# Norm statistics moved into the combine stage, expert weights laid out by expert, and 31 tiles' normalisation moved into the first expert group

## Chip, core and metric

The kernel runs on one core of a Trainium2 chip. The metric is the device time of one execution in microseconds (us); lower is better. The core has five engines that run their own instruction queues and wait for each other by semaphores: TensorE (PE), VectorE (DVE), ScalarE (ACT), GpSimd (POOL) and SyncE (SP, which only starts transfers).

## What is computed

One layer over N = 6250 nodes with D = 256 features and 200,000 edges sorted by their target, in float32:

```python
xn = _layernorm(x)
x = x + gnn(xn, src, dst) + mix(xn)          # graph convolution + linear attention
x = x + ffn(_layernorm(x))                   # 8 experts, all applied, router softmax
# end of gnn: h is the convolution's output (6250 x 256)
mean = sum(h) / n;  hc = h - gn_mean_scale * mean
var  = sum(hc * hc) / n
out  = relu(gn_weight * hc * rsqrt(var + EPS) + gn_bias)
# ffn, for each expert e
h = relu(bn1(x @ W1[e] + b1[e]));  h = relu(bn2(h @ W2[e] + b2[e]))
y = y + w[e] * (h @ Wo[e] + bo[e])
```

The statistics `mean` and `var` run over all nodes, so no node can be normalised before the convolution of the last is done.

## The kernel before

Nodes lie in 49 tiles of 128 rows (the last has 106). The program has four stages.

1. Preparation, and then the gather over all edges in 98 windows of 16, where POOL fetches a row per partition and step, ACT weights it and DVE runs the segmented maximum and sums. It ends near 2077 us.
2. Combine (`combine` on DVE, `add_up` on PE, `spread`, `hand_own` and `h_out` on ACT): for each tile POOL fetches the finished sums, DVE forms products, PE adds them up while it transposes them, and ACT copies the result h into `HT` (features on partitions) and sums it per feature into `hsum`.
3. The head, between combine and experts. DVE makes the mean from `hsum`; ACT squares all of `HT` shifted by that mean, with sums in `vsum`; DVE makes the scale `g_A` and shift `g_B`. Then each chunk of four tiles goes ACT (`norm_chunk`, relu of scale and shift, into `hr`), PE (`turn_chunk`, transposes back to nodes on partitions), DVE (`add_chunk`, adds it to X). In between, the first three tiles get their second layer norm (`front`, `front_root`, `front_turn`, `front_out`). The weights of the experts were loaded in six transfers that start when combine ends. ACT rounds each of the three weight tensors (`upper`, 4096 columns each) over what was `HT`, and the rest after rounding is subtracted by POOL for the first tensor and by DVE for the other two.
4. The experts: 13 groups of tiles, three tiles in the first (group 0, 384 columns) and four in most others. For each expert `e` PE runs layer 1 of expert e+1 (`layer(0, ...)`, 12 matmuls), layer 2 of expert e (`layer(1, ...)`, 12 matmuls) and layer 3 of expert e-1 (`layer3`, 18 matmuls). ACT evacuates layers 1 and 2 (`evac`), DVE splits each into rounded part and rest (`split`, a cast and a subtraction) and adds the weighted layer 3 to X (`add_half`). Only one buffer holds each layer's split. So the split for layer 2's input waits until layer 2 of the expert before is done, and the split for layer 3's input until layer 3 of the expert before is done. The same loop also carries the router's softmax and the next group's layer norm, in steps called by `between` on DVE.

Every engine's order is written out by hand, and nothing is reordered. The waits that bear on the change:

```python
                    v.wait_ge(layer3_made, g * (2 * ROUNDS) + ((e - 1 if e else -2) * 2 + 2 + L3_START))   # split(1, ...)
            pe.wait_ge(branch_added, NT + BO_START)      # all 49 tiles added before the first expert
```

## Time and profile before

| | |
|---|---|
| median of 3 runs | 3221.36 us (3220.51 to 3223.12) |
| the profiled execution | 3220.38 us, its span 3218.6 us |
| busy in the span | PE 1434.7, DVE 2121.0, ACT 1517.2, POOL 1676.0 us |
| chain that ended last, by engine | PE 31%, POOL 27%, issue 17%, DMA 13%, ACT 5%, DVE 5% |

Times in the profile count from the span's start. The execution is 1.8 us longer than its span. The chain is followed back from the last instruction, at each step to what released it; "issue" is time in which an engine waited for nothing that the profile shows. An engine's busy time is an average over stages with different limits, so a stage is read by its own window. A bracket at the end of a timeline row gives the idle time of the engine ahead of the row and what ended it.

### The profile page before, as it was taken

How to read it: one execution, taken by the hardware profiler on the slowest of the kernel's cores; microseconds unless marked ns; L12 is line 12 of the kernel's file. 1: busy time of each engine (PE TensorE's matmuls, PEld its weight loads, DVE VectorE, ACT ScalarE, POOL GpSimd, SP SyncE). 2: the span in 40 equal slices, each digit the busy share in tenths (PEclk: the TensorE clock that was granted, in tenths of full speed). 3: DMA queues.
4: the chain of work that ended last, by engine and by line, in shares of the span. 5: the costliest groups of instructions: out<-in, count | busy, mean ns of one | idle time of the engine just before them, and what ended most of it. 6: DMA issues, size and time to landing. Idle time of an engine off the chain costs nothing.

```text
span 3218.6 us, 42466 instructions
## 1 busy us (share of the span) xinstructions
PE 1434.7 (45%) x7699; PEld 1189.4 (37%) x7699; DVE 2121.0 (66%) x5289; ACT 1517.2 (47%) x4761; POOL 1676.0 (52%) x1739
## 2 busy tenths in 40 slices
PE   5211111222222222222200000078599999999998
PEld 4111111111111111111100000067498888888898
DVE  6565555655555577777755555499677777767776
ACT  3344444444444477666644444433644443333343
POOL 6577777777777777777777777677100000000000
PEclk9555555555555555555555555599899999999999
DMA  7566666666666666666666666533200000000000
GB/s 212 166 231 225 227 222 230 220 231 224 223 224 223 220 225 223 223 223 224 217 212 216 214 212 213 188 62 57 82 6 7 8 8 8 8 8 7 14 8 10
DMA packets 177263, 479.76 MB, mean 149 GB/s; under 512 B 42481, under 2 KB 99899, under 8 KB 152073
## 3 DMA queue, kind: packets, MB, share of 16 engines
q1 hardware_dynamic: 112136, 358.07, 29.2%
q0 software_dynamic: 61536, 119.51, 15.9%
q10 hardware_dynamic: 3488, 0.86, 0.1%
q8 instruction: 58, 0.95, 0.1%
q14 instruction: 45, 0.36, 0.0%
HBM read 153.67 MB, written 324.64 MB: 149 GB/s over the span
## 4 chain that ended last, share of the span: by engine, by line
PE 31%; POOL 27%; issue 17%; DMA 13%; ACT 5%; DVE 5%; POOLq 0%; DVEq 0%; ACTq 0%; SPq 0%
POOL R L575 25%; PE bank L1086 17%; DMA R<-scratch_table,iw 12%; PE bank L1102 9%; PE bank L1037 3%; DVE AUX L1516 3%; ACT bank L678 2%; POOL R L556 1%; ACT bank L677 1%; DVE R L1384 1%; PE bank L1111 1%; DVE R L1381 0%; DMA scratch_table<-TB 0%; ACT L677 0%; ACT TB L777 0%
## 5 line engine op out<-in xcount | busy, mean ns | idle before, releaser
L575 POOL DMA_INDIRECT R<-scratch_table,iw x1568 | 1481.8, 945 | 477.8 <-issue 445.3
L1381 DVE SCALAR_TENSOR_TENSOR R<-R,AUX,bank 128x128 f32<-128x128 f32 x1568 | 538.5, 343 | 746.5 <-ACT bank L678 725.1
L677 ACT ACTIVATE bank<-R 128x128 f32<-128x128 f32 x1568 | 425.9, 272 | 849.7 <-DMA R<-scratch_table,iw 844.8
L1384 DVE SCALAR_TENSOR_TENSOR R<-R,AUX,bank 128x256 f32<-128x256 f32 x1568 | 743.9, 474 | 0.2 <-issue 0.2
L678 ACT ACTIVATE bank<-R 128x128 f32<-128x128 f32 x1568 | 552.3, 352 | 0.0
L938 PE MATMUL bank<-AUX 128*128 128x224 f32 (+2 forms) x588 | 234.2, 562 | 623.3 <-DVE CB L1399 385.4
L801 ACT ACTIVATE TB<-bank,bnb,bns 128x512 f32<-128x512 f32 (+1 forms) x416 | 289.3, 749 | 411.7 <-PE bank L1086 406.0
L938 PEld LDWEIGHTS bank<-AUX 128*128 128x128 f32 x588 | 160.8, 328 | 682.6 <-issue 435.3
L1647 DVE CAST TB_rounded<-TB 128x1024 fp32r<-128x1024 f32 (+1 forms) x208 | 138.0, 663 | 228.6 <-PE bank L1086 142.1
L1102 PE MATMUL bank<-R_rounded,TB_rounded 128*128 128x256 f32 x1568 | 268.8, 283 | 3.2 <-DVE X L1661 3.2
L1649 DVE TENSOR_TENSOR TB_rounded<-TB,TB_rounded 128x1024 fp32r<-128x1024 f32 (+1 forms) x208 | 242.1, 1164 | 7.1
L1086 PE MATMUL bank<-CB_rounded,R_rounded 128*128 128x512 f32 (+1 forms) x832 | 236.7, 386 | 7.1 <-issue 3.5
L1086 PE MATMUL bank<-TB_rounded,R_rounded 128*128 128x512 f32 (+1 forms) x832 | 234.3, 383 | 0.5 <-issue 0.5
L1102 PEld LDWEIGHTS bank<-R_rounded,TB_rounded 128*128 128x128 f32 x1568 | 224.1, 189 | 8.6 <-DVE TB_rounded L1649 3.7
L1022 PE MATMUL bank<-ident,R 128*128 128x128 f32 x3 | 0.9, 429 | 465.1 <-DVE R L1384 465.1
L965 PE MATMUL bank<-AUX 128*128 128x129 f32 (+1 forms) x98 | 38.9, 499 | 356.9 <-ACT AUX L693 356.9
L1022 PEld LDWEIGHTS bank<-ident,R 128*128 128x128 f32 x3 | 0.5, 211 | 465.8 <-DVE R L1381 465.8
L1037 PE MATMUL bank<-ident,AUX 128*128 128x128 f32 x1176 | 151.8, 280 | 45.1 <-DVE AUX L1516 42.2
L1661 DVE SCALAR_TENSOR_TENSOR X<-bank,wsm,X 128x256 f32<-128x256 f32 (+1 forms) x392 | 166.0, 477 | 6.5 <-DVE wsm L1627 3.6
L1516 DVE TENSOR_TENSOR AUX<-bank,AUX 128x1024 f32<-128x1024 f32 x147 | 170.1, 1208 | 0.0
L965 PEld LDWEIGHTS bank<-AUX 128*128 128x128 f32 (+1 forms) x98 | 24.4, 309 | 391.1 <-ACT AUX L693 381.5
L1086 PEld LDWEIGHTS bank<-TB_rounded,R_rounded 128*128 128x128 f32 x832 | 152.3, 188 | 26.2 <-issue 0.5
(289 smaller groups left out, 2382.7 us busy)
## 6 DMA issues: line engine op xcount, KB each, us to landing
scratch_sums<-R SPq DMA_DIRECT2D x196, 1024.0 KB, 5.3
scratch_maxes<-R SPq DMA_DIRECT2D x196, 512.0 KB, 2.9
R<-scratch_table,iw POOLq DMA_INDIRECT x1568, 2.6
AUX<-scratch_xt SPq DMA_DIRECT2D x147, 128.0 KB
scratch_xt<-AUX SPq DMA_DIRECT2D x49, 128.0 KB
X<-in_x SPq DMA_DIRECT2D x3, 2048.0 KB, 18.1
out_y<-X SPq DMA_DIRECT2D x10, 512.0 KB
AUX<-in_L_ffn_W SPq DMA_DIRECT2D x4, 1024.0 KB, 9.2
```

What stands on the lines that cost most here:

```text
L575: pool.indirect_dma_start(out=ring[:, u, 0:RW], out_offset=None, in_=tbl[:, :], in_offset=bass.IndirectOffsetOnAxis(ap=iw[:, u:u + 1], axi ...
L677: act.activation(pair[u % PR][:, 0:BF], ring[:, u, 0:BF], ACT.Copy)
L678: act.activation(pair[u % PR][:, BF:2 * BF], ring[:, u, 0:BF], ACT.Copy, scale=ring[:, u, BF:BF + 1]).then_inc(row_weighted, 1)
L801: act.activation(hf[:, l, m * w:(m + 1) * w], bank[2 * l + m][:, 0:w], ACT.Relu, bias=bias, scale=scale).then_inc(sh, 1)
L938: mm = pe.matmul(bank[to + h][:, 0:c1 - c0], xl[:, h, k, :], wc[:, k, c0:c1], start=(k == 0), stop=(k == KD - 1))
L1037: mm = pe.matmul(bank[1 + b][:, f * P:(f + 1) * P], prod[:, b, k, f * P:(f + 1) * P], ident[:, :], start=(k == 0), stop=(k == KC - 1), is_ ...
L1086: mm = pe.matmul(bank[2 * l + m][:, 0:w], EWP[l][wp][:, e, k, m * P:(m + 1) * P], rhs[:, xp, k * w:(k + 1) * w], start=(wp == 0 and xp == ...
L1102: mm = pe.matmul(bank[4 + p][:, (s - s0) * D:(s - s0 + 1) * D], hid[1][:, xp, k * w + s * P:k * w + (s + 1) * P], EWP[2][wp][:, e, k, :], ...
L1381: v.scalar_tensor_tensor(out=stm[:, u, :], in0=stm[:, pv, :], scalar=neg[:, bass.ds(w * U + u, 1)], in1=pair[u % PR][:, 0:BF], op0=ALU.add ...
L1384: v.scalar_tensor_tensor(out=sts[:, u, :].rearrange("p (a b) -> p a b", a=2), in0=sts[:, pv, :].rearrange("p (a b) -> p a b", a=2), scalar ...
L1516: v.tensor_tensor(prod[:, b, k0:k0 + BASES, :].rearrange("p k (h f) -> p k h f", h=HEADS), bcast(c[:, k0:k0 + BASES, :].unsqueeze(3), [P, ...
L1649: v.tensor_tensor(hid[l][:, 1, 0:KD * w], hf[:, l, 0:KD * w], as_f32(hid[l][:, 0, 0:KD * w]), ALU.subtract).then_inc(hidden_lower_made[l], 1)
```

## The change

- The squares are taken in the combine stage. After each tile's `h_out`, ACT squares the tile before it around that tile's own mean (`squares`, two instructions of 128 columns, into a free PSUM bank). After the last tile DVE merges the 49 tiles' sums and means into the variance in 16 small instructions; the pass of ten instructions over `HT` is gone.
- The weights are laid out by expert (W1, W2 and Wo of an expert side by side, 1536 columns) and loaded by expert, 24 transfers of 256 KB. Experts 0 and 1 are loaded as soon as the gather is over, and `got` and `prod` lie behind them; the others are loaded when combine ends. `upper` rounds one expert at a time, and POOL subtracts all of them, in six instructions of 256 columns per expert. DVE subtracts none.
- The tiles are normalised in 25 pairs (`norm_pair`, `turn_pair`, `add_pair`). Nine pairs (18 tiles) are added ahead of the experts, and a tenth is normalised by ACT. The other 16 are turned and added inside group 0, three per expert, all through the one PSUM bank 6: a pair's transposes wait until the pair before has been added.
- In group 0, layer 1 of expert e waits for that expert's rest from POOL. The root in the first layer norm is taken by ACT's Sqrt and DVE's reciprocal, where there were two functions with a table load each.

```diff
+        EWN = 3 * KD * D
+        o = 2 * EWN
+        got = AUX[:, o:o + GR * ST].rearrange("p (u f) -> p u f", f=ST)
...
+        EW, EWH, EWL = [[t[:, e * EWN:(e + 1) * EWN] for e in range(EX)] for t in (AUX, R1H, AUXH)]
+        EWP = [t[:, 0:EX * EWN].rearrange("p (e l k n) -> p e l k n", e=EX, l=3, k=KD) for t in (R1H, AUXH)]
+        EWT = EWN // D
...
+        HS = 4
+        hr = CB[:, HB:HB + HS * KD * 2 * P].rearrange("p (b k n) -> p b k n", b=HS, k=KD)
...
+            def load_expert(e):
+                if e >= 3:
+                    sp.wait_ge(experts_loaded[e % 3], 48 * (e // 3))
+                for l, name in enumerate(("L0_ffn_W1", "L0_ffn_W2", "L0_ffn_Wo")):
+                    sp.dma_start(EW[e].rearrange("p (l k n) -> p l k n", l=3, k=KD)[:, l, :, :],
+                                 a[name][e, :, :].rearrange("(k p) n -> p k n", p=P)).then_inc(experts_loaded[e % 3], 16)
+            sp.wait_ge(indices_copied, 2 * WIN + 2)
+            sp.wait_ge(carries_scanned, AGGS)
+            for e in range(2):
+                load_expert(e)
...
             sp.wait_ge(h_summed, done(NT - 1))
...
+            for e in range(2, EX):
+                load_expert(e)
...
+            for e in range(EX):
+                pool.wait_ge(weights_upper_made, e + 1)
+                for n in range(EWT):
+                    t = pool.tensor_tensor(EWL[e][:, n * D:(n + 1) * D], EW[e][:, n * D:(n + 1) * D], as_f32(EWH[e][:, n * D:(n + 1) * D]), ALU.subtract)
+                t.then_inc(weights_lower_made, 1)
...
+            def squares(n, w=P):
+                act.wait_ge(h_copied, done(n))
+                for k in range(KD):
+                    i = n * KD + k
+                    if i >= 4:
+                        act.wait_ge(squares_summed, i - 3)
+                    act.activation(bank[0][:, i % 4 * P:i % 4 * P + w], HT[:, n, k, 0:w], ACT.Square, scale=-float(w), bias=hsum[:, k, n:n + 1],
+                                   accum_out=vsum[:, k, n:n + 1]).then_inc(squares_summed, 1)
...
+                    squares(n - 1)
+            squares(NT - 1, LAST)
             act.wait_ge(norm_parts_made, 1)
...
+            act.activation(g_r, g_v, ACT.Sqrt).then_inc(norm_root_made, 1)
+            def norm_pair(j):
+                tiles, w = (2, P) if j < PAIRS else (1, LAST)
+                if j >= HS:
+                    act.wait_ge(chunk_turned, j - HS + 1)
                 for k in range(KD):
...
+                    m = act.activation(hr[:, j % HS, k, 0:tiles * w].rearrange("p (i m) -> p i m", m=w), HT[:, 2 * j:2 * j + tiles, k, 0:w],
                                        ACT.Relu, scale=g_A[:, k:k + 1], bias=g_B[:, k:k + 1])
                 m.then_inc(chunk_normed, 1)
...
+                if isinstance(G, int) and G == 0:
+                    act.sem_inc(front_log_made, 1)
+                    act.activation(ln[:, 1, 0:ng], ln[:, 0, 0:ng], ACT.Sqrt).then_inc(front_root_made, 1)
+                    return
...
+                opening = isinstance(g, int) and g == 0
                 for e in range(EX):
                     if e == 6 and w_next:
                         front_out(g + 1, 1 - gb, 1, w_next)
+                    if opening and e + 2 < EX:
+                        upper(e + 2)
                     if e + 1 < EX:
                         evac(0, g, e + 1, w, (e + 1) * KD)
                     elif w_next:
                         evac(0, g + 1, 0, w_next, 0)
+                    if opening and EARLY + 1 + 3 * e < PAIRS_OF_TILES:
+                        norm_pair(EARLY + 1 + 3 * e)
                     evac(1, g, e, w, e * KD)
+                    if opening:
+                        for j in range(EARLY + 2 + 3 * e, min(EARLY + 4 + 3 * e, PAIRS_OF_TILES)):
+                            norm_pair(j)
...
+            def upper(e):
+                act.wait_ge(experts_loaded[e % 3], 48 * (e // 3 + 1))
+                act.wait_ge(chunk_normed, (e + 1) * EWT // 2)
+                act.activation(EWH[e], EW[e], ACT.Copy).then_inc(weights_upper_made, 1)
+            act.wait_ge(norm_parts_made, 2)
+            for j in range(3):
+                norm_pair(j)
+            upper(0)
             front_root(0, EDGE // P)
...
+            for j in range(3, 6):
+                norm_pair(j)
             upper(1)
...
+            for p in range(2):
+                front_out(0, 0, p, EDGE)
+            for j in range(6, EARLY + 1):
+                norm_pair(j)
...
+            def turn_pair(j):
+                tiles, w = (2, P) if j < PAIRS else (1, LAST)
+                to = bank[4 + j % 2 if j < EARLY else 6]
+                pe.wait_ge(chunk_normed, j + 1)
+                if j >= 2:
+                    pe.wait_ge(branch_added, j - 1 if j <= EARLY else j)
+                for t in range(tiles):
+                    for k in range(KD):
+                        mm = pe.transpose(to[0:w, t * D + k * P:t * D + (k + 1) * P], hr[:, j % HS, k, t * w:(t + 1) * w], ident[:, :])
+                mm.then_inc(chunk_turned, 1)
...
+                elif isinstance(G, int) and G == 1:
+                    pe.wait_ge(branch_added, PAIRS_OF_TILES)
...
+                if l == 0 and isinstance(g, int) and g == 0:
+                    pe.wait_ge(weights_lower_made, e + 1)
...
+                if isinstance(g, int) and g == 0 and e == 0:
+                    pe.wait_ge(branch_added, EARLY)
...
+                    pairs = range(EARLY + 3 * e, min(EARLY + 3 * e + 3, PAIRS_OF_TILES)) if isinstance(g, int) and g == 0 else ()
...
+                    for j in pairs[0:1]:
+                        turn_pair(j)
                     layer(1, g, e, gb, w)
+                    for j in pairs[1:2]:
+                        turn_pair(j)
...
+                    for j in pairs[2:3]:
+                        turn_pair(j)
...
+            for j in range(5):
+                turn_pair(j)
+            for p in range(2):
+                front_turn(0, p, EDGE)
+            for j in range(5, EARLY):
+                turn_pair(j)
...
+            ch.mark(v.tensor_tensor(dev[:, :, :], hsum[:, :, :], bcast(per_node.unsqueeze(1), all_tiles), ALU.mult))
+            ch(v.tensor_reduce(g_t, hsum[:, :, :], AX.X, ALU.add))
...
+            v.wait_ge(squares_summed, KD * NT)
+            ch(v.tensor_tensor(vsum[:, :, :], vsum[:, :, :], bcast(per_node2.unsqueeze(1), all_tiles), ALU.mult))
+            ch(v.tensor_tensor(vsum[:, :, :], vsum[:, :, :], dev[:, :, :], ALU.add))
+            ch(v.tensor_reduce(g_t, vsum[:, :, :], AX.X, ALU.add))
+            v.scalar_tensor_tensor(out=g_v, in0=g_t, scalar=1.0 / N, in1=g_q, op0=ALU.mult, op1=ALU.add).then_inc(norm_parts_made, 1)
...
+            def add_pair(j):
+                tiles, w = (2, P) if j < PAIRS else (1, LAST)
+                x1 = X3[0:w, 2 * j:2 * j + tiles, :].rearrange("p i f -> p (i f)")
+                v.wait_ge(chunk_turned, j + 1)
+                v.tensor_tensor(x1, x1, bank[4 + j % 2 if j < EARLY else 6][0:w, 0:tiles * D], ALU.add).then_inc(branch_added, 1)
+            def front(G, step, gb, w=GN, pairs_ready=PAIRS_OF_TILES):
...
+                    pairs = range(EARLY + 3 * e, min(EARLY + 3 * e + 3, PAIRS_OF_TILES)) if opening else ()
...
+                            front(g + 1, (e, place), 1 - gb, w_next, EARLY if opening else PAIRS_OF_TILES)
...
                     between(-1)
+                    for j in pairs[0:1]:
+                        add_pair(j)
...
                     between(0)
+                    for j in pairs[1:2]:
+                        add_pair(j)
                     split(1, g, e, w)
...
+                    for j in pairs[2:3]:
+                        add_pair(j)
...
+                    for j in pairs[2:3]:
+                        add_pair(j)
+            add_pair(0)
+            add_pair(1)
             for e in range(2, 6):
                 for place in range(5 if e == 5 else 6):
...
+                    front(0, (e, place), 0, EDGE, 2)
+                if e == 3:
+                    add_pair(2)
+            add_pair(3)
+            add_pair(4)
             front(0, (5, 5), 0, EDGE)
             front(0, (6, -1), 0, EDGE)
...
+            for j in range(5, EARLY):
+                add_pair(j)
```

The change is written in another order of code, so here is what stands on each engine. On PE, in group 0 around layers 2 and 3 of expert 2 and 1. `TB` and `CB` name the hidden and input buffers, L1086 (L1112 after) is `layer`, L1121 (L1147) transposes the router's weights, L1102 (L1128) is `layer3`. Before:

```order
L1086 MATMUL bank<-CB_rounded,R_rounded 128x384 x4
L1086 MATMUL bank<-TB_rounded,R_rounded 128x384 x2
L1086 MATMUL bank<-TB_rounded,AUX_rounded 128x384 x2
L1086 MATMUL bank<-TB_rounded,R_rounded 128x384 x2
L1086 MATMUL bank<-TB_rounded,AUX_rounded 128x384 x2
L1086 MATMUL bank<-TB_rounded,R_rounded 128x384 x4
L1121 MATMUL bank<-ident,wsm 8x128 x3
```

And after, where L1078 is `turn_pair`:

```order
L1112 MATMUL bank<-CB_rounded,R_rounded 128x384 x4
L1078 MATMUL bank<-ident,CB 128x128 x4
L1112 MATMUL bank<-TB_rounded,R_rounded 128x384 x2
L1112 MATMUL bank<-TB_rounded,AUX_rounded 128x384 x2
L1112 MATMUL bank<-TB_rounded,R_rounded 128x384 x2
L1112 MATMUL bank<-TB_rounded,AUX_rounded 128x384 x2
L1112 MATMUL bank<-TB_rounded,R_rounded 128x384 x4
L1078 MATMUL bank<-ident,CB 128x128 x4
L1147 MATMUL bank<-ident,wsm 8x128 x3
```

Four transposes now stand between layer 1 and layer 2 of an expert's round, and four behind layer 2; four more stand behind layer 3.

On DVE, the same round. L1647 and L1649 (after: L1689 and L1691) are the two instructions of a `split`, L1661 (L1703) is `add_half`, L1573 (L1613) the statistics of the next group's tiles. Before:

```order
L1647 CAST TB_rounded<-TB 128x768
L1649 TENSOR_TENSOR TB_rounded<-TB,TB_rounded 128x768
L1647 CAST TB_rounded<-TB 128x768
L1649 TENSOR_TENSOR TB_rounded<-TB,TB_rounded 128x768
L1661 SCALAR_TENSOR_TENSOR X<-bank,wsm,X 128x256 x2
L1573 BN_STATS bn<-X 128x6 x2
L1661 SCALAR_TENSOR_TENSOR X<-bank,wsm,X 128x256
L1573 BN_STATS bn<-X 128x6 x2
```

And after, where L1587 is `add_pair`:

```order
L1587 TENSOR_TENSOR X<-X,bank 128x512 x2
L1689 CAST TB_rounded<-TB 128x768
L1691 TENSOR_TENSOR TB_rounded<-TB,TB_rounded 128x768
L1587 TENSOR_TENSOR X<-X,bank 128x512
L1689 CAST TB_rounded<-TB 128x768
L1691 TENSOR_TENSOR TB_rounded<-TB,TB_rounded 128x768
L1703 SCALAR_TENSOR_TENSOR X<-bank,wsm,X 128x256 x2
L1613 BN_STATS bn<-X 128x6 x2
L1703 SCALAR_TENSOR_TENSOR X<-bank,wsm,X 128x256
L1613 BN_STATS bn<-X 128x6 x2
L1587 TENSOR_TENSOR X<-X,bank 128x512 x2
```

A pair is added ahead of the round's first split (the second of the "x2" at the top), one between the splits, and the third (the first of the "x2" at the bottom) behind everything else of the round.

On ACT, in the head, from the end of the statistics to the first evacuation. L787 (after: L805) normalises, L813 (L835) copies the first group's input, L845 (L875) is `upper`. Before, without the loop that follows:

```order
L787 ACTIVATE TB<-R,gst 128x512 x6
L806 ACT_TABLE_LOAD
L806 ACTIVATE ln<-ln 128x3
L808 ACT_TABLE_LOAD
L808 ACTIVATE ln<-ln 128x3
L787 ACTIVATE TB<-R,gst 128x512 x2
L813 ACTIVATE CB_rounded<-bank 128x2x256
L813 ACTIVATE CB_rounded<-bank 128x2x128
L845 ACTIVATE R_rounded<-AUX 128x4096
```

And after, up to the first evacuation (L819):

```order
L805 ACTIVATE CB<-R,gst 128x256 x6
L875 ACTIVATE R_rounded<-AUX 128x1536
L826 ACTIVATE ln<-ln 128x3
L805 ACTIVATE CB<-R,gst 128x256 x6
L875 ACTIVATE R_rounded<-AUX 128x1536
L835 ACTIVATE CB_rounded<-bank 128x2x256
L835 ACTIVATE CB_rounded<-bank 128x2x128
L805 ACTIVATE CB<-R,gst 128x256 x8
L819 ACTIVATE TB<-bank,bnb,bns 128x384 x2
```

Ahead of the first evacuation stand 20 normalising instructions of 256 columns and two roundings, where there were 24 of 512, two of 106 and three roundings.

## Rows read from the trace of the kernel before

**Rows 1.** Windows: stretch, its us, then busy us per engine, PE clock, DMA

```profile
2150.00:2200.00 50.00, 42.48 (x336) 35.83 (x335) 50.00 (x57) 19.38 (x98) 37.55 (x30) 1.00 0.38 60
```

**Rows 2.** Chain of waits, end of combine: start us, us, what

```profile
2277.01 0.60 ACT R L741 x4
...
2278.50 13.31 ACT TB L777 x20
```

**Rows 3.** Timeline of DVE and ACT, the statistics and the first normalisation

```profile
2277.63 0.26 DVE L1526 TENSOR_REDUCE gst<-hsum 128x2 f32<-128x98 f32 x1 [2.68 <-ACT R L741]
2277.92 0.16 DVE L1527 SCALAR_TENSOR_TENSOR gst<-gst,gpar 128x2 f32<-128x2 f32 x1
...
2294.05 2.93 ACT L787 ACTIVATE TB<-R,gst 128x512 f32<-128x512 f32 x4 [1.61 <-DVE gst L1538]
```

**Rows 4.** Groups of instructions by form: count, busy us, mean ns, idle before

```profile
L705 ACT ACTIVATE X<-X,TABS 128x256 f32<-128x256 f32 x1 | 0.6, 584 | 0.0
L845 ACT ACTIVATE R_rounded<-AUX 128x4096 fp32r<-128x4096 f32 x3 | 10.7, 3609 | 0.0
L606 POOL TENSOR_TENSOR AUX_rounded<-AUX,R_rounded 128x4096 fp32r<-128x4096 f32 x1 | 8.9, 8904 | 52.3 <-ACT R_rounded L845 52.3
```

**Rows 5.** Timeline of the head, from the input copies to the first layer

```profile
2307.85 0.87 ACT L813 ACTIVATE CB_rounded<-bank 128x512 fp32r<-128x512 f32 x2 [4.25 <-PE bank L1067]
...
2322.47 1.26 PE L1051 MATMUL bank<-ident,TB 128*128 128x128 f32 x8 [0.30 <-DVE X L1547]
...
2323.28 1.29 DVE L1547 TENSOR_TENSOR X<-X,bank 128x512 f32 x2 [0.27 <-PE bank L1051]
...
2328.14 0.62 PE L1086 MATMUL bank<-CB_rounded,R_rounded 128*128 128x384 f32 x2 [0.51 <-DVE X L1547]
```

**Rows 6.** Timeline, group 0: PE and DVE after the first layer

```profile
2329.70 8.76 DVE L1712 TENSOR_TENSOR AUX_rounded<-AUX,R_rounded 128x4096 fp32r<-128x4096 f32 x2 [1.62 <-ACT R_rounded L845]
...
2333.88 0.83 PE L1086 MATMUL bank<-CB_rounded,R_rounded 128*128 128x384 f32 x2 [3.04 <-ACT TB L801]
```

**Rows 7.** Chain of waits in group 0, from expert 3 to 5

```profile
2354.38 4.19 PE bank L1086 x24
...
2360.70 4.19 PE bank L1086 x24
...
2374.06 0.44 PE bank L1067 x4
```

**Rows 8.** Timeline of group 0: layer 3, split, add_half, statistics, router parts

```profile
2350.43 1.27 DVE L1661 SCALAR_TENSOR_TENSOR X<-bank,wsm,X 128x256 f32<-128x256 f32 x3 [0.19 <-DVE wsm L1627]
...
2352.00 0.48 PE L1102 MATMUL bank<-R_rounded,TB_rounded 128*128 128x256 f32 x2
...
2354.55 0.56 DVE L1647 CAST TB_rounded<-TB 128x768 fp32r<-128x768 f32 x1 [0.91 <-PE bank L1102]
...
2355.15 0.96 DVE L1649 TENSOR_TENSOR TB_rounded<-TB,TB_rounded 128x768 fp32r<-128x768 f32 x1
...
2357.86 0.74 DVE L1573 BATCH_NORM_STATS2 bn<-X 128x6 f32<-128x256 f32 x2
...
2363.32 0.55 DVE L1631 TENSOR_TENSOR TABS_rounded<-bank,TABS_rounded 8x384 fp32r<-8x384 f32 x1
...
2364.85 0.48 DVE L1661 SCALAR_TENSOR_TENSOR X<-bank,wsm,X 128x256 f32<-128x256 f32 x1
```

**Rows 9.** Windows of a few us, columns as in rows 1

```profile
2285.00:2289.00 4.00, 0.00 (x0) 0.00 (x0) 0.00 (x0) 4.00 (x5) 0.00 (x0) 0.50 1.09 348
...
2320.00:2324.00 4.00, 3.13 (x21) 2.05 (x20) 3.29 (x6) 3.89 (x7) 1.21 (x1) 1.00 0.00 0
...
2334.00:2336.00 2.00, 2.00 (x7) 2.00 (x8) 2.00 (x2) 0.29 (x1) 0.00 (x0) 0.51 0.03 8
```

**Rows 10.** Chain of waits, end of the gather

```profile
2077.80 4.62 DMA scratch_sums<-R
...
2084.68 2.79 DMA R<-scratch_sums,fidx
```

More of the change, by code:

```diff
@@ L57 @@
 UNITS = 2 * PASS
-VCH = 12
-CH = 4
-NCH = NT // CH
-BO_START = 4
+PAIRS_OF_TILES = PAIRS + 1
+EARLY = 9
 GT = 4
@@ L1519, in combine @@
                                     ALU.mult).then_inc(products_made, 1)
+            for to, value, last in ((per_node, 1.0 / P, 1.0 / LAST), (per_node2, 1.0 / P ** 2, 1.0 / LAST ** 2), (nodes_in, float(P), float(LAST))):
+                v.memset(to[:, 0:NT - 1], value)
+                ch.mark(v.memset(to[:, NT - 1:NT], last))
             for n in range(NT):
                 combine(n)
+            all_tiles = [P, KD, NT]
             v.wait_ge(h_copied, done(NT - 1))
-            ch(v.tensor_reduce(g_m, hsum[:, :, :], AX.X, ALU.add))
@@ L1667, in group @@
             def group(g, gb, w, w_before, w_next):
+                opening = isinstance(g, int) and g == 0
                 for e in range(EX):
+                    pairs = range(EARLY + 3 * e, min(EARLY + 3 * e + 3, PAIRS_OF_TILES)) if opening else ()
                     def between(place):
```

138 lines of the change are left out of this document (31 added, 107 removed).

## The prediction, made before the changed kernel ran

> **What bounds the kernel now.** I read the windows by stage first, then the chain of waits, then the timeline of the two places where the chain changes engine. In combine DVE is busy for all of the 50 us shown and ACT for 19.4 [rows 1], so DVE sets that stage's pace and ACT has 60% free. Then comes the head: ACT's ten squaring instructions hold everyone for 13.3 us [rows 2], the first normalisation starts at 2294.05 [rows 3], the first layer at 2328.14 [rows 5]. In group 0 PE goes from 2354.38 to 2360.70, 6.3 us, for one expert's round without waiting [rows 7]: PE bounds the experts. The gather before 2077 us and everything behind group 0 stay as they are, so the sum is made over the head and group 0, against the profiled execution (3220.4 us, 1.0 below the median of the runs).
>
> **Squares: -11.1 us.** ACT's extra work in combine is as much as `h_out` costs, four records in 0.60 us [rows 2]. It goes on top of about 1.4 us per 3.6 us tile (19.4 of 50 in rows 1, some 14 tiles), and the weights it spreads are made a tile ahead, so it costs nothing; without that cover it would be 49 x 0.6 = 29 us. Behind combine the mean starts at 2277.63 [rows 3], the squares end at 2278.50 + 13.31 = 2291.81 [rows 2], and a reduction and a small step of 0.2 each follow: 14.6 us until the variance is there. Instead there are 16 DVE instructions: eight over 98 columns at up to 0.26 and eight over 2 columns at 0.16 [rows 3], 3.4 us. ACT's last two squarings (1.2 us) lie beside them. The saving is 14.6 - 3.4, some 11.1 us. Call the moment at which the scale is ready T; it was 2294.05 and becomes about 2283.
>
> **From T to the first layer: 34.1 us become 16.1.** Before it is 2328.14 - 2294.05. After, ACT paces it. Two tiles cost two instructions of 256 columns. Four of 512 take 2.93, 0.73 each [rows 3], which halves to 0.37; the one row of 256 columns has 584 ns alone [rows 4], perhaps 0.52 at the pace of a queue, as ACT's fixed part doesn't halve. I take 1.05 per pair, ten pairs 10.5. Two roundings of 1536 columns: 3609 x 1536/4096 = 1.35 plus the fixed part, 1.5 each, 3.0. Input copies 0.9 [rows 5]. The wait for the first tiles' variance, about 1.5, since ACT has only 4.7 us of work ahead of the root. Together 15.9; the last turn and its latency overlap except for 0.2. POOL's rests for experts 0 and 1 are done by then.
>
> **Group 0, where it is given back.** To the same place in the program, the end of layer 3 of expert 4, before takes 2374.06 - 2294.05 = 80.0 us from T [rows 7]. That includes a stall of 3.0 us on ACT, whose evacuation stood behind two roundings, while DVE made rests for 8.8 us [rows 6].
>
> After, 16 pairs are added here. On PE alone four transposes take 0.6 (eight in 1.26 [rows 5]), three pairs per round 1.8, so a round would be 8.1. But the order of the rows makes a longer loop. The first turn of a round waits until the third pair of the round before is added, and that add stands last on DVE, behind `split(1, ...)`, which waits for layer 3. Around the loop: turn 0.6; layer 2, half of 4.19, 2.1 [rows 7]; turn 0.6; layer 3 until the cast starts, 2352.00 to 2354.55, 2.55; cast and subtraction 1.56 [rows 8]; add_half and what `between` puts beside it; the add 0.65 (two in 1.29 [rows 5]); semaphore 0.1. That is 8.2 plus the middle part:
> - expert 1: add_half 1.3 and a softmax product, 1.6 [rows 8]; ACT comes 0.8 late, because it waited for the softmax before its third rounding. 10.6.
> - expert 2: four statistics at 0.37, 2.6 [rows 8], and 0.2 for the router's transposes. 11.0.
> - expert 3: router parts, 2363.32 to 2364.85, 1.5, plus 1.3 and two short ones, 3.0 [rows 8]. 11.2.
> - expert 4: five small ones and two normalisations, about 2.6. 10.8.
>
> The opening, from the first layer to the first turn of expert 1's round, is the chain layer 1 twice (4.2), router (1.2), turn, layer 2, and then split, add, split, softmax, add on DVE: I get 14.4. Expert 5 needs a turn, layer 2, the next group's transposes and layer 3: 5.4. Sum from T: 16.1 + 14.4 + 10.6 + 11.0 + 11.2 + 10.8 + 5.4 = 79.5. So of the 18 us won ahead of the group, 17.5 are given back in it. Cover of the rest: ACT has 3.1 of pairs and 1.5 of rounding per round besides its four evacuations, under 11; DVE's adds are in the loop already.
>
> **Early transfers: +0.5 us.** Six transfers of 256 KB start at about 2079, while the last stores are under way (4.62 us) and ahead of the fix-up gather (2.79) which the end of the gather waits for [rows 10]. Transfers run at 348 GB/s in the head [rows 9], so 1.5 MB take 4.5 us. Nothing, or 2 us in each of those two steps: 0 to 4. The Trainium skill, *Trainium Kernel Development and Optimization*, Key Constraints, says that transfers from all queues share the same 16 DMA engines and interleave, which speaks for the upper end; by it the sum would lose 4 instead of 0.5.
>
> **Sum.** -11.1 - 0.5 + 2.8 + 0.5 = -8.3 us, 3212.1 for a profiled execution and 3213 for the median.
>
> **POOL's rests.** 1536 columns at 8.9 us for 4096 [rows 4] are 3.3 us per expert in proportion, 0.56 for each of six instructions; no row has a small one, so their fixed part is open. Hidden up to about 5.3 us per expert in expert 1's round and about 11 in the others.
>
> **Rivals.**
> - *The loop doesn't bind* (DVE has the third add done before PE asks): rounds of 8.1 to 8.5, four rounds 10 us shorter, and with them no pauses, so no clock loss: -21, 3200. For it: DVE was idle before many casts. Against: the written order. 0.13.
> - *No change.* POOL and DVE get in each other's way, or the transfers or the clock take their upper ends. One place: POOL reads two operands from SBUF while DVE's splits do too; in the trace the one POOL instruction ran beside DVE adds with one operand in PSUM, so no row shows it. If a split waits one POOL instruction (0.56 to 0.85) for each of its two, five rounds lose 6 to 8 us: 3219 to 3221. 0.26. The Trainium skill, *SBUF — State Buffer*, Who interferes with whom, says that DVE and GpSimd share a port pair that is locked for the whole instruction, and that a DVE instruction with two SBUF inputs contends with a GpSimd instruction that reads SBUF. It would give this rival's time.
> - *Slower, by the clock.* In group 0 PE works for some 60% of the time. If that leaves it at 1.2 GHz throughout, turns, layer 2 and turn, layer 3 double: 5.4 us in each of five rounds, 27 more instead of 2.8: +16, 3237. Against it: with PE busy 3.13 of 4 us the clock was 1.00 [rows 9], and pauses here are longer. It decides from about 17 us of cold rounds' cost. 0.09.
> - *Slower, by POOL.* Each instruction at 2.1 us instead of 0.56, 12.8 per expert: one wait of 5.7 and five of 1.8, with the rest +6.4. At 3 us each, 18 per expert, 5.7 + 35 more than the forecast: near 3254. 0.04.
>
> **How the numbers follow.** The forecast, -5.5 to -12 with its own range 3208 to 3216, has 0.48. A measurement of this kernel tells about 0.2%, 6.4 us, from no change, so a small part of the forecast (0.02) counts as same. Faster 0.46 + 0.13 = 0.59; same 0.28; slower 0.13. The range takes in half of the first rival and all of the second: 3201 to 3222.
>
> **What would show it.** T at about 2283; first layer at about 2299; in group 0 PE waits for DVE's X ahead of turns, 2.5 to 3 us in experts 2 to 4, rounds near 11 us; layer 3 of expert 4 ends near 2365; combine at 3.6 us a tile. Wrong if rounds are 8 or 13, if POOL's rests take over 5 us per expert, if the clock is below 0.8 over the group, or if the fix-up gather takes well over 2.8 us.

## The result and the profile after

The changed kernel takes 3213.85 us (median of 11 runs, 3211.14 to 3216.65), the kernel before 3220.61 (11 runs on the same chip, 3218.12 to 3224.16): a ratio of 0.9978, with a 95% interval of 0.9968 to 0.9987. It is 6.8 us faster, or 0.2%; 3213 was forecast. The profiled executions have spans of 3212.1 and 3218.6, 6.5 apart.

The timeline of DVE and ACT shows the new statistics (first and last instruction of sixteen), the root and the first pair:

```profile
2278.57 0.26 DVE L1558 TENSOR_TENSOR dev<-hsum,TABS 128x98 f32<-128x98 f32 x1 [2.68 <-ACT R L757]
...
2281.69 0.16 DVE L1574 SCALAR_TENSOR_TENSOR gst<-gst 128x2 f32<-128x2 f32 x1
...
2281.88 0.20 ACT L797 ACTIVATE gst<-gst 128x2 f32<-128x2 f32 x1 [1.85 <-DVE gst L1574]
2283.69 3.06 ACT L805 ACTIVATE CB<-R,gst 128x256 f32<-128x256 f32 x6 [1.61 <-DVE gst L1580]
```

The 13.3 us of squaring [rows 2] are gone, and T is 2283.69 instead of 2294.05 [rows 3]. The last row also prices a pair: six instructions in 3.06, so 1.02 per pair. From here to the first layer, and then at the end of layer 3 of expert 4 (chain of waits):

```profile
2299.58 0.99 PE L1112 MATMUL bank<-CB_rounded,R_rounded 128*128 128x384 f32 x2
```

```profile
2363.84 2.14 PE bank L1128 x18
```

The first layer stands 15.9 behind T (34.1 before), and layer 3 of expert 4 ends at 2365.98 (2374.06 before, [rows 7]). Between them the turns of the pairs set the pace. This is the timeline of PE; "<-DVE X" is the wait for the add of the pair before. The rows are the third turn of the opening, then the first turn of the rounds of experts 1 to 5:

```profile
2311.80 1.09 PE L1078 MATMUL bank<-ident,CB 128*128 128x128 f32 x4 [2.46 <-DVE X L1587]
2315.74 0.60 PE L1078 MATMUL bank<-ident,CB 128*128 128x128 f32 x4
...
2325.90 0.63 PE L1078 MATMUL bank<-ident,CB 128*128 128x128 f32 x4 [1.40 <-DVE X L1587]
...
2336.49 0.63 PE L1078 MATMUL bank<-ident,CB 128*128 128x128 f32 x4 [2.42 <-DVE X L1587]
...
2347.16 0.63 PE L1078 MATMUL bank<-ident,CB 128*128 128x128 f32 x4 [2.45 <-DVE X L1587]
...
2359.50 0.64 PE L1078 MATMUL bank<-ident,CB 128*106 128x128 f32 x2 [3.79 <-DVE X L1587]
```

The rounds take 10.2, 10.6, 10.7 and 12.3 us. In the longest, that of expert 4, DVE's small steps are slow beside POOL (timeline of DVE):

```profile
2355.59 0.67 DVE L1633 TENSOR_SCALAR ln<-ln 128x4 f32<-128x4 f32 x1
2356.30 0.64 DVE L1636 TENSOR_TENSOR ln<-ln 128x4 f32<-128x4 f32 x1
...
2357.66 1.10 DVE L1600 TENSOR_SCALAR CB<-X,ln 128x256 f32<-128x256 f32 x2
2358.68 0.67 DVE L1587 TENSOR_TENSOR X<-X,bank 128x512 f32<-128x512 f32 x1
```

The windows (columns as in [rows 1]; the last but two is the clock that PE was granted, 1.00 for 2.4 GHz and 0.50 for 1.2 GHz) show which of the waits cost clock: the first (1.09 for four transposes that take 0.63 elsewhere) and the last, not those of 1.40, 2.42 and 2.45. The last row here is the very end of the program, from the last layer 3:

```profile
2312.00:2316.00 4.00, 4.00 (x19) 3.97 (x19) 1.95 (x5) 3.11 (x4) 0.87 (x2) 0.65 0.00 0
2324.00:2328.00 4.00, 2.60 (x17) 2.30 (x16) 2.44 (x5) 2.21 (x4) 3.11 (x5) 1.00 0.01 2
2336.00:2340.00 4.00, 3.51 (x25) 3.50 (x26) 1.60 (x4) 1.08 (x3) 2.20 (x4) 1.00 0.00 0
2348.00:2352.00 4.00, 4.00 (x31) 3.96 (x30) 2.40 (x3) 3.19 (x7) 3.32 (x5) 1.00 0.00 0
2360.00:2364.00 4.00, 4.00 (x20) 3.97 (x20) 0.84 (x2) 0.85 (x2) 0.00 (x0) 0.68 0.00 0
3201.70:3205.70 4.00, 3.93 (x20) 3.96 (x21) 1.19 (x3) 0.00 (x0) 0.00 (x0) 0.57 0.02 4
```

The same place in the kernel before, at the same distance from its end:

```profile
3208.20:3212.20 4.00, 2.59 (x21) 2.56 (x21) 2.40 (x6) 0.00 (x0) 0.00 (x0) 1.00 0.00 0
```

So 6.5 us is a sum of four stretches. The second and the third were meant to change, and the early transfers lie in the first:

| stretch | before | after | difference |
|---|---|---|---|
| start to end of combine (last transpose on PE) | 2276.97 | 2277.92 | +0.95 |
| combine to T | 17.1 | 5.8 | -11.3 |
| T to the end of layer 3 of expert 4 | 80.0 | 82.3 | +2.3 |
| from there to the end | 844.5 | 846.1 | +1.6 |

The first row depends on when the gather ends, which varies. From the start of its last store on (chain of waits; 4.62 us in [rows 10]) it is free of that:

```profile
2077.58 5.73 DMA scratch_sums<-R
```

This store takes 1.1 us longer than before, and from its start to the end of combine the program takes 200.3 us instead of 199.2. The fix-up gather behind it takes 2.73 (2.79 before).

### The profile page after: what moved, and what is told of

It is laid out like the page before. It is cut to its first block, busy times and chain, and to the rows that moved or that the text cites. A ratio compares the mean times of both kernels' runs of the same rounds, so it can differ in the third digit from the quotient of the medians.

```text
span 3212.1 us, 42698 instructions
## 1 busy us (share of the span) xinstructions
PE 1437.6 (45%) x7699; PEld 1192.0 (37%) x7699; DVE 2119.7 (66%) x5304; ACT 1544.4 (48%) x4964; POOL 1699.1 (53%) x1786
## 3 DMA queue, kind: packets, MB, share of 16 engines
q0 software_dynamic: 60720, 119.54, 15.9%
## 4 chain that ended last, share of the span: by engine, by line
PE 31%; POOL 28%; issue 18%; DMA 13%; DVE 6%; ACT 4%; POOLq 0%; DVEq 0%; ACTq 0%; SPq 0%
POOL R L589 26%; PE bank L1112 17%; DMA R<-scratch_table,iw 11%; PE bank L1128 9%; PE bank L1063 3%; DVE AUX L1543 2%; ACT bank L694 2%; POOL R L570 1%; ACT bank L693 1%; DVE R L1411 1%; PE bank L1137 1%; DMA scratch_table<-TB 0%; ACT L693 0%; DVE R L1408 0%; PE bank L1093 0%
## 5 line engine op out<-in xcount | busy, mean ns | idle before, releaser
L819 ACT ACTIVATE TB<-bank,bnb,bns 128x512 f32<-128x512 f32 (+1 forms) x416 | 289.5, 749 | 417.5 <-PE bank L1112 417.1
L1689 DVE CAST TB_rounded<-TB 128x1024 fp32r<-128x1024 f32 (+1 forms) x208 | 138.7, 667 | 238.1 <-PE bank L1112 152.1
L1128 PE MATMUL bank<-R_rounded,TB_rounded 128*128 128x256 f32 x1568 | 270.1, 284 | 3.2 <-DVE X L1703 3.2
L1691 DVE TENSOR_TENSOR TB_rounded<-TB,TB_rounded 128x1024 fp32r<-128x1024 f32 (+1 forms) x208 | 242.6, 1166 | 7.1
L1112 PE MATMUL bank<-CB_rounded,R_rounded 128*128 128x512 f32 (+1 forms) x832 | 237.5, 387 | 3.9 <-issue 3.6
L1112 PE MATMUL bank<-TB_rounded,R_rounded 128*128 128x512 f32 (+1 forms) x832 | 235.5, 384 | 0.0
L1128 PEld LDWEIGHTS bank<-R_rounded,TB_rounded 128*128 128x128 f32 x1568 | 225.0, 190 | 8.5 <-DVE TB_rounded L1691 3.7
L1703 DVE SCALAR_TENSOR_TENSOR X<-bank,wsm,X 128x256 f32<-128x256 f32 (+1 forms) x392 | 166.0, 476 | 7.7 <-DVE wsm L1669 3.5
L1112 PEld LDWEIGHTS bank<-TB_rounded,R_rounded 128*128 128x128 f32 x832 | 152.7, 189 | 25.7
```

The lines of the kernel that those rows point to most:

```text
L819: act.activation(hf[:, l, m * w:(m + 1) * w], bank[2 * l + m][:, 0:w], ACT.Relu, bias=bias, scale=scale).then_inc(sh, 1)
L1112: mm = pe.matmul(bank[2 * l + m][:, 0:w], EWP[wp][:, e, l, k, m * P:(m + 1) * P], rhs[:, xp, k * w:(k + 1) * w], start=(wp == 0 and xp == ...
L1128: mm = pe.matmul(bank[4 + p][:, (s - s0) * D:(s - s0 + 1) * D], hid[1][:, xp, k * w + s * P:k * w + (s + 1) * P], EWP[wp][:, e, 2, k, :], ...
L1691: v.tensor_tensor(hid[l][:, 1, 0:KD * w], hf[:, l, 0:KD * w], as_f32(hid[l][:, 0, 0:KD * w]), ALU.subtract).then_inc(hidden_lower_made[l], 1)
```

## The experiments

All kernels, beside the kernel before on the same chip. Stretches are from one profile each, read in the same way as in the table above; "end" is the last stretch.

| kernel | us | ratio to before, interval | combine ends | T to first layer | T to L3 of expert 4 | end |
|---|---|---|---|---|---|---|
| full change | 3213.9 | 0.9978 (0.9968 to 0.9987) | 2277.9 | 15.9 | 82.3 | 846.1 |
| squares_only | 3210.0 | 0.9970 (0.9958 to 0.9981) | 2274.9 | 34.5 | 81.8 | 845.4 |
| late_loads | 3212.5 | 0.9974 (0.9965 to 0.9983) | 2274.9 | 15.9 | 84.7 | 845.7 |
| third_first | 3202.6 | 0.9946 (0.9933 to 0.9960) | 2277.1 | 15.9 | 73.3 | 844.7 |
| two_per_round | 3209.8 | 0.9966 (0.9954 to 0.9978) | 2275.6 | 19.5 | 82.0 | 843.7 |
| all_ahead | 3218.8 | 0.9987 (0.9978 to 0.9997) | 2275.5 | 30.8 | 88.7 | 847.0 |
| pool_one | 3219.0 | 0.9989 (0.9979 to 0.9998) | 2279.2 | 17.5 | 87.7 | 846.1 |
| pool_zeros | 3212.8 | 0.9968 (0.9955 to 0.9980) | 2277.2 | 15.7 | 82.6 | 845.7 |
| squares_thrice | 3215.9 | one run | 2277.8 | 15.9 | 82.7 | 846.3 |
| warm | 3210.8 | 0.9971 (0.9961 to 0.9981) | 2277.1 | 15.9 | 81.7 | 845.4 |
| third_twelve | 3203.9 | 0.9951 (0.9937 to 0.9964) | 2277.8 | 15.0 | 74.0 | 844.6 |
| third_late | 3203.1 | 0.9942 (0.9928 to 0.9956) | 2278.2 | 15.6 | 72.3 | 844.7 |
| third_late_warm | 3202.4 | 0.9936 (0.9923 to 0.9950) | 2278.9 | 15.9 | 73.1 | 842.8 |

Read the column of combine's end first: it goes from 2274.9 to 2279.2 in kernels that are the same up to there but for the early transfers. Nearly all of that lies ahead of the gather's last store, whose start goes from 2075.6 to 2079.9. No difference of 2 us between two profiles means anything if it lies there, so the reasons are read from T on, and those of the early transfers from that store on.

**squares_only**: the kernel before with `squares` (one tile behind `h_out`) and the new statistics, and nothing else.

```diff
+                if n >= 1:
+                    squares(n - 1)
```

> The kernel before with one part of the change: squares in combine and the new statistics. Weights by kind, their rests on DVE and all 25 pairs ahead of the experts stay as before. My sum: the scale is ready 11.1 us earlier (2283.0) and nothing behind it changes, so the time is 11 us under the kernel before, 3209.5, and below the full change by 4 us: the interleaving of pairs and experts then cost more than it brought. Rival, the interleaving pays: this kernel ends at 3216 or more, since part of the 11 us is lost again before the first layer (which would come less than 10 us earlier than 2328.1).

Combine to T is 5.8 here too, against 17.1, and ACT is busy for 29.94 of 50 us in combine:

```profile
2150.00:2200.00 50.00, 42.48 (x335) 35.91 (x334) 50.00 (x57) 29.94 (x154) 36.83 (x31) 1.00 0.36 59
```

Against 19.38 of [rows 1] that is 0.76 per tile of 3.6, and DVE is still busy for all of the 50. This part alone gives 10.7 us, and its median is 3.9 under the full change, as expected (4), though the intervals of the two ratios overlap. The rival (3216 or more) is excluded. From T to the end it takes 927.3, the full change 928.4. Its code behind T is that of before, which took 924.6; 1.8 of the 2.7 more lie before the end of layer 3 of expert 4, where the clock is low for longer (0.79, 0.50 and 0.86 in the windows from 2320 to 2332). So what the change does behind T brought nothing, and whether it cost a few us the intervals leave open.

**squares_thrice** does every squaring three times.

```diff
+                    for to in (bank[6], bank[7]):
+                        act.activation(to[:, i % 4 * P:i % 4 * P + w], HT[:, n, k, 0:w], ACT.Square, scale=-float(w), ...)
```

> The full change with each squaring of the combine stage done three times (two results dropped). ACT was busy for 2.93 us of a tile's 3.6; 4 more instructions at 0.37 make 4.4. Theory 1, the cover is 0.7 us per tile: the tile takes 4.4, combine grows by some 39 us, 3253. Theory 2, records overlap and ACT has more room than its busy time says: combine grows by under 10 us.

Theory 2. In the windows ACT is busy for 44.78 us and DVE still for all 50:

```profile
2150.00:2200.00 50.00, 42.74 (x336) 36.10 (x336) 50.00 (x56) 44.78 (x209) 37.11 (x31) 1.00 0.36 59
```

Combine does not grow (2277.8); only combine to T does, by 1.6, for the last tiles' squares. My 2.93 us per tile was a sum of records of groups, and records on ACT overlap: 0.36 for a squaring beside a pitch of 0.33 (two in 0.65), and a read of the accumulator that begins inside the instruction before it. The busy time of a window counts that once. It says 2.2 per tile with the squares once.

**third_first** moves the third add of a round ahead of `add_half` and the steps around it.

```diff
+                    for j in pairs[2:3]:
+                        add_pair(j)
                     if e == 1:
                         v.wait_ge(router_made, g + 1)
                     for p in range(2):
...
-                    for j in pairs[2:3]:
-                        add_pair(j)
```

> The full change, with the third add of a round on DVE moved ahead of the round's add_half and between steps. Theory 1, the loop through the third add sets the rounds: its middle part falls out of it, rounds of experts 1 to 4 come down from 10.2, 10.6, 10.7, 12.3 to about 8.5 to 9, PE no longer waits for X over 1.5 us, and the end of layer 3 of expert 4 is 6 to 9 us earlier: 3206. Theory 2, DVE's total work or POOL's rests set the round, and the place of the add does not matter: rounds within 0.5 of what they were, 3213.

Theory 1, and it is 11.3 us faster than the full change by the medians, 10 by the two ratios. PE's first turns of experts 1 to 5:

```profile
2313.50 0.60 PE L1078 MATMUL bank<-ident,CB 128*128 128x128 f32 x4
...
2322.64 0.63 PE L1078 MATMUL bank<-ident,CB 128*128 128x128 f32 x4
...
2330.75 0.63 PE L1078 MATMUL bank<-ident,CB 128*128 128x128 f32 x4
...
2339.73 0.60 PE L1078 MATMUL bank<-ident,CB 128*128 128x128 f32 x4
...
2349.75 0.40 PE L1078 MATMUL bank<-ident,CB 128*106 128x128 f32 x2 [0.34 <-DVE X L1587]
```

Rounds of 9.1, 8.1, 9.0 and 10.0 (the last row is the smaller last pair). The waits in group 0, of the full change and of third_first (us in total, times, longest):

```profile
PE bank L1078 <- DVE X L1587: 13.9, 8, 3.8
```

```profile
PE bank L1078 <- DVE X L1587: 4.5, 5, 2.4
```

One order of DVE's instructions was worth 9.0 us in T to layer 3 of expert 4, and it took the low clock away with it: every window of group 0 from 2304 to 2368 shows 1.00. With a low stretch at 1.4 us, 2.8 of the 9.0 are the clock's; one pause in the opening is still 2.44 long, and the clock stayed up there.

**two_per_round** and **all_ahead** move pairs from group 0 to the head. This is the edit of two_per_round; all_ahead has 25 for 13.

```diff
-EARLY = 9
+EARLY = 13
+PER = 2
```

> The full change with 13 pairs ahead of the experts and two per round instead of 9 and three. Theory 1 (loop): the first layer comes 4.1 us later (four pairs at 1.02), but no turn waits for an add behind split(1), rounds fall to about 8.0 (PE 7.5, DVE 8), four rounds give 12 us back and the opening 2: the end is 9 to 10 us earlier, 3204. Theory 2 (something else sets the round, DVE with POOL's port or ACT): rounds stay near 10.5, and the later first layer makes it 3 to 4 us slower, 3217.

> The full change with all 25 pairs ahead of the experts, none in group 0. The head grows by 16 pairs at 1.02, 16.3 us. Theory 1 (the loop of turns and adds made the rounds long): group 0, 66.4 us from the first layer to the end of layer 3 of expert 4, falls to about 43 (before 45.9, with a stall of 3.0); the end is 7 us earlier, 3207. Theory 2 (POOL's rests at 4.3 us per expert and their hold on DVE set the rounds): rounds of 8 and more, group 0 not under 50, and the end within 1 us of the full change or later.

Theory 1 was too optimistic for both. two_per_round lies between its two theories. Its end of layer 3 comes 8.3 behind the one before for experts 1 and 2, as worked out, and then 11.2 and 13.5. Its chain shows what came next: ACT, which stands in `front_root` for group 1 with two table loads, while a rounding, two evacuations and the next pair are queued behind it, and then the small steps of DVE's `between`; the clock falls to 0.67 and 0.70 behind the waits. ACT's wait in `front_root`:

```profile
2340.57 0.20 ACT L829 ACTIVATE ln<-ln 128x4 f32<-128x4 f32 x1 [2.15 <-DVE ln L1622]
```

all_ahead saves 8.6 us in group 0 (57.8 from the first layer to that mark, not 43) and pays 15.0 for it in the head. Its waits in group 0 name POOL:

```profile
PE bank L1113 <- POOL AUX_rounded L622: 11.2, 3, 5.5
```

This is what theory 2 foretold (group 0 not under 50, no gain in the end). `upper(e + 2)` rounds one expert per round on ACT, and in rounds this short the rest of the next expert is not ready. One of those waits follows ten microseconds in which POOL made two rests in a row, slowed to 0.87 us per instruction by DVE:

```profile
2354.15 10.47 POOL L622 TENSOR_TENSOR AUX_rounded<-AUX,R_rounded 128x256 fp32r<-128x256 f32 x12 [5.84 <-ACT R_rounded L876]
```

No kernel here has the weights by expert and their rests on POOL as its only change; all_ahead comes nearest to it.

**pool_one**, **pool_zeros**, **third_twelve** change the size or kind of POOL's instructions only, the first two in the full change and third_twelve in third_first. pool_zeros leaves the lower parts of the weights out of the computation.

```diff
-                for n in range(EWT):
-                    t = pool.tensor_tensor(EWL[e][:, n * D:(n + 1) * D], EW[e][...], as_f32(EWH[e][...]), ALU.subtract)
+                t = pool.tensor_tensor(EWL[e], EW[e], as_f32(EWH[e]), ALU.subtract)
```

> The full change, with the rest of an expert made by one POOL instruction of 1536 columns instead of six of 256. Theory 1, POOL and DVE lock each other out for a whole instruction: small DVE steps now wait up to 4 us instead of 0.5, at least once per round; the sum of rounds in group 0 grows by 4 to 12 us. Theory 2, the slow DVE rows only share a rate with POOL: the longest small step stays under 1 us, and the time is within 2 us of the full change.

> The full change, but POOL writes zeros in place of the weights' lower parts (memset, same six pieces), so it reads nothing; the lower parts are left out of the computation. Theory 1, POOL's reads hold up DVE: the small DVE steps return to 0.16, the cast to 0.56, the subtraction to 0.96, the round of expert 4 comes down from 12.3 to 10.8 and the end is 2 to 4 us earlier. Theory 2, it is POOL's use of the memory in general or another cause: the steps stay at 0.65.

> third_first, with the rest of an expert made in twelve POOL instructions of 128 columns instead of six of 256. A small DVE step beside POOL took 0.15 with zeros, 0.69 with six pieces and 3.40 with one, so about 0.4 with twelve. Theory 1, the hold is one POOL instruction long: the splits and small steps in group 0 lose less, and T to the end of layer 3 of expert 4 falls from 73.3 to about 72. Theory 2, each hand-over costs by itself: POOL's total per expert rises over 5 us, splits take as long as before or longer, 73.5 to 75.

The same small step of DVE in the round of expert 4 (L1630; L1629 in pool_one), in the order full change, pool_one, pool_zeros, third_twelve:

```profile
2354.19 0.69 DVE L1630 TENSOR_TENSOR ln<-ln 128x4 f32<-128x4 f32 x1
```

```profile
2359.60 3.40 DVE L1629 TENSOR_TENSOR ln<-ln 128x4 f32<-128x4 f32 x1
```

```profile
2355.68 0.15 DVE L1630 TENSOR_TENSOR ln<-ln 128x4 f32<-128x4 f32 x1
```

```profile
2348.31 0.41 DVE L1630 TENSOR_TENSOR ln<-ln 128x4 f32<-128x4 f32 x1
```

And POOL's groups, of the same four kernels:

```profile
L621 POOL TENSOR_TENSOR AUX_rounded<-AUX,R_rounded 128x256 fp32r<-128x256 f32 x48 | 34.0, 742 | 65.2 <-ACT R_rounded L875 65.2
```

```profile
L620 POOL TENSOR_TENSOR AUX_rounded<-AUX,R_rounded 128x1536 fp32r<-128x1536 f32 x8 | 28.6, 3572 | 74.0 <-ACT R_rounded L874 74.0
```

```profile
L621 POOL MEMSET AUX_rounded<- 128x256 f32 x48 | 12.6, 305 | 85.5 <-ACT R_rounded L875 85.5
```

```profile
L621 POOL TENSOR_TENSOR AUX_rounded<-AUX,R_rounded 128x128 fp32r<-128x128 f32 x96 | 46.9, 527 | 48.0 <-ACT R_rounded L875 48.0
```

A step of four columns takes 3.40 beside POOL instructions of 3.57, 0.69 beside 0.74, 0.41 beside 0.53, and 0.15 beside POOL that reads nothing. So it waits for about one POOL instruction, and sharing a rate (theory 2 of pool_one) is excluded. The Trainium skill, *SBUF — State Buffer*, Who interferes with whom, says just that: the shared ports are locked for the whole instruction, and a DVE instruction with two SBUF inputs contends with a GpSimd instruction that reads SBUF. DVE's adds with one operand in PSUM are untouched (0.68 in all four).

In time, one large piece costs 5.4 us from T on, and 3.5 by the two ratios, whose intervals overlap. Not all of it is the wait on DVE. 1.6 us lie ahead of the first layer, where a DVE step of 128x3 ahead of the root takes 2.57 (0.56 in the full change). The rounds grow by 3.4 us, less than the 4 to 12 of theory 1, and 2.8 of that are two more low stretches at 1.4 (windows at 0.73 and 0.57), behind pauses of 2.42 and 2.46. The step of 3.40 is the only one of its kind in group 0.

Zeros gave nothing in total (82.6). The last round fell from 13.5 to 11.5 by the ends of layer 3, but two rounds before it fell to the low clock (0.72 and 0.57) that had not done so in the full change. With the low stretches taken out at 1.4 each (four here, two in the full change), 82.6 and 82.3 become 77.0 and 79.5: by this estimate POOL's reads cost 2.5 us.

Twelve pieces are not shown to be better than six. DVE's step waits less, but POOL needs 5.9 us per expert instead of 4.3, and it is 74.0 against 73.3 to the end of layer 3 of expert 4, as theory 2 had it. That includes a low stretch in the opening (0.65) that third_first doesn't have, so the 0.7 can be the clock's; the ratios don't tell the two apart.

**warm** fills PE's waits, to see what the clock costs.

```diff
+                    if pairs:
+                        pe.wait_ge(layer2_copied, e * 2 + 2)
+                        for n in range(10):
+                            pe.transpose(bank[2 + n // 4 % 2][...], ident[:, :], ident[:, :])
```

> The full change, with ten transposes of the identity (some 1.5 us at 2.4 GHz) on PE ahead of the first turn of each round in group 0, where it waits for X; their result is dropped. From T to the end of layer 3 of expert 4 takes 82.3 in the full change with two stretches at a lower clock, 84.7 in late_loads and 82.6 in pool_zeros with three or four. Theory 1, pauses of 2.4 us and over let the clock fall in some rounds: with the filled pauses it stays at 1.00 in rounds 2 to 5, and the stretch takes 79 to 80.5. Theory 2, the clock falls for another reason or the dummies delay the turns: as many low stretches as before, 82 or more.

The clock is 1.00 in all windows from 2304 to 2368. By the ends of layer 3 the rounds are 10.6, 10.3, 10.7 and 12.1, against 10.5, 10.3, 10.7 and 13.5 in the full change: one low stretch cost 1.4. The other, in the opening, is gone too, but the filling stood in the way there. In total 81.7 instead of 82.3: the clock stayed up as theory 1 said, its sum (79 to 80.5) was not reached. That the filling did it is not shown by this one profile, since two pauses stayed long, 2.35 in the opening, where nothing was filled, and 2.72 at the end of expert 4's round.

**late_loads**, **third_late** and **third_late_warm**: all experts loaded behind combine, in the full change, in third_first, and with PE's last wait filled as well.

```diff
-            for e in range(2):
-                load_expert(e)
             sp.wait_ge(h_summed, done(NT - 1))
-            for e in range(2, EX):
+            for e in range(EX):
                 load_expert(e)
```

> The full change, but experts 0 and 1 are loaded behind the combine stage like the others. Theory 1, early transfers delay the gather before combine: combine ends at 2277.0 instead of 2277.9, the weights of expert 0 (0.75 MB) land within 4 us and are there before ACT rounds them, 3.1 us behind T or a little later; the end is 0.5 to 1 us earlier. Theory 2, the early load is worth something: ACT waits for the transfer before its first rounding, the first layer comes 1 to 3 us later than 15.9 behind T, and the end is 0 to 2 us later.

> third_first, with experts 0 and 1 loaded behind combine. In the nine profiles with early loads the gather ahead of combine has one fix-up transfer at 3.7 to 3.8 us, in the three without at 2.5 to 2.6, so combine should end 1.1 us earlier; expert 0's weights still land before ACT rounds them. Theory 1, the two edits add up: 1.1 us under third_first, 3201.5. Theory 2, the weights come late for the faster program: the first layer is later than 15.9 behind T, and the time is 3202.6 or more.

> third_late, with 14 transposes of the identity ahead of the very last layer 3, where PE waits 2.7 us for a split and where nine of ten profiles show a granted clock of 0.57 to 0.79 behind the wait; their result is dropped. Theory 1, the idle time in that place lowers the clock: now 1.00, and the last layer 3 takes 2.1 to 2.3 us instead of up to 3.6, the end 0.7 to 1.4 us earlier. Theory 2, the clock falls there for another reason: it stays at 0.57 to 0.79 and the time is that of third_late.

The first layer is not later (15.9, 15.6, 15.9 behind T), so the early loads bring nothing. What they cost can be seen in two transfers. The last store of the gather, on the chain of waits, takes 5.72 to 5.78 us in all nine profiles with early loads and 4.61 to 4.62 in all five without. From its start to the end of combine it is 199.9 to 200.4 us with and 199.0 to 199.3 without: about 1.1 us, as theory 1 had it, though for another transfer. The one that it named, the fix-up gather of the maxima, lands in 3.7 to 3.8 us with early loads and in 2.5 to 2.6 without, but the gather of the sums behind it ends the wait. The medians don't show the 1.1 us: the ratios of third_late and third_first (0.9942 and 0.9946) don't tell them apart. late_loads' 84.7 has low clocks in three rounds (0.58, 0.70, 0.50).

For the end, third_late and third_late_warm, each at the same distance from its end as the windows above:

```profile
3190.50:3194.50 4.00, 4.00 (x21) 4.00 (x21) 1.11 (x3) 0.00 (x0) 0.00 (x0) 0.57 0.01 4
```

```profile
3190.20:3194.20 4.00, 2.86 (x24) 2.58 (x22) 2.41 (x6) 0.00 (x0) 0.00 (x0) 1.00 0.00 0
```

The wait of 2.7 us in this place is in every kernel, and in all but the kernel before and this one the profile shows 0.57 to 0.79 behind it. Filled down to 1.1 us, the clock is 1.00, as theory 1 said, and the last stretch is 842.8 instead of 844.7. The medians (3202.4 and 3203.1) don't tell the two apart.

## Why the prediction came out as it did

- *Squares, -11.1.* Right: -11.3 (14.6 less 3.4 is 11.2, not 11.1). The statistics took 3.3 (3.4), the squares no time in combine (192.3 us from the fix-up gather to its end, in both profiles). The extra load on ACT was 0.76 per tile, for 0.60.
- *From T to the first layer, 16.1.* Right: 15.9, and 15.6 to 15.9 in every kernel with nine pairs ahead and six pieces on POOL.
- *Group 0, the loop.* The mechanism was right, and third_first shows it by taking it away. Without the clock's part the opening was 14.8 (14.4; third_first, with the clock at 1.00, has 14.7), and the rounds 10.2, 10.6 and 10.7 (10.6, 11.0, 11.2). The round of expert 4 was mis-sized: 12.3 for 10.8. Its five small steps were priced from rows in which POOL stood still, and three of them took 0.64 to 0.69 instead of 0.16, and the normalisations 1.10 instead of 0.74. From the first of these to the add it is 4.5 us, beside zeros 2.4 (the prediction's middle part was 2.6). That is the port contention which I had put into a rival and left out of the sum. The rival priced it for the splits, five rounds at once (6 to 8 us); in the trace the 14 splits lost 1.2 us together (means of 612 and 988 ns, against 559 and 959 beside zeros), and expert 4's middle part 2.0. POOL's rests took 4.3 us per expert for 3.3, which made nobody wait. The misses cancel: without the clock's 2.8 it is 79.5 for 79.5.
- *PE's clock, +2.8.* Two low stretches at 1.4, as taken. I had named four pauses of 2.5 to 3 us, in the opening (expert 0) and in the rounds of experts 2, 3 and 4. They were 2.46, 2.42, 2.45 and 3.79, and the first and the last lowered the clock. In pool_zeros, pauses of 2.43 and 2.44 in place of the middle two did so as well. "Two of four" was luck within 0 to 5.6. The price of one, 1.4, is that of the round of expert 4 against warm. What decides in which pause it falls stays open.
- *Early transfers, +0.5.* Mis-sized: 1.1, within 0 to 4. The store took 1.1 longer, the gather of the sums nothing (2.73 for 2.79). The upper end, 4, for which the prediction gave a reason, is not borne out.
- *The stretch behind group 0, taken as unchanged.* This step failed: +1.6. 1.35 of it is the last layer 3, whose matmuls ran at 0.57 in the profile of after and at 1.00 in that of before. Of the 13 profiles in which the pause ahead of it is 2.7 us, that of the kernel before is the only one at 1.00, and my sum, made against that one execution, took the rare case for the rule.
- *The sum.* -11.1, -0.5, +2.8 and +0.5 were expected, -8.3; the profiles gave -11.3, +2.3 (both middle terms), +0.95 and +1.6, -6.5. The medians gave -6.8. That the total is this close owes something to luck: expert 4's round, the early transfers and the end were each 0.6 to 1.6 us over, the other rounds and the gather's own scatter under.
- *The rivals.* "The loop doesn't bind" is excluded by third_first. "Slower by the clock" is excluded: the clock came back within a few us of each pause. "POOL at 2.1 per instruction" is excluded: 0.74 (six at 2.1 are 12.6, not 12.8). "No change by POOL's port" had its mechanism confirmed and its price too high.

## What to carry to other kernels

When work is moved into a loop of engines, write down the order on each engine and ask what stands ahead of the one instruction for which the other engine waits. Here a third add behind the round's slow steps ate what the move had won, and moving that one line gave another 10 to 11 us, more than the whole change. Run the parts of a change alone: the squares by themselves were at least as fast as all of it. When small steps stand in such a loop, the length of one instruction on POOL is what each can lose, so cut POOL's work in pieces, but look at their sum too (3.6 us per expert in one piece, 4.3 in six, 5.9 in twelve). Compare two profiles stretch by stretch from a common event, and put that event close to what changed: the end of combine varied by 4 us, but counted from the gather's last store it showed 1.1 us of early transfers in every profile.
